# Staging the routed weights of a mixture-of-experts layer one block ahead

**Profile.** One profiled execution on the slowest core, in us unless ns is written; L12 is line 12 of the kernel. 1 busy time (PEld: TensorE's weight loads), 2 busy tenths in 40 slices (PEclk: granted clock), 3 DMA queues, 4 the chain that ended last, 5 costly groups with the idle time before them and its releaser, 6 DMA issues.

```text
span 4642.6 us, 71638 instructions; the slowest of 8 cores (4550.9 to 4642.6 us)
## 1 busy us (share of the span) xinstructions
PE 4053.0 (87%) x26658; PEld 2394.8 (52%) x26658; DVE 1584.8 (34%) x2894; ACT 1067.3 (23%) x2055; POOL 683.5 (15%) x713
## 2 busy tenths in 40 slices
PE   5789999984777778999999999998899998985788
PEld 3344444433555555656666666656565663432333
DVE  5356852004566661121121111111111212333556
ACT  2223222114666661101111111101111111110122
POOL 2100000000000002222222222221222213332000
PEclk8899999997999999999999999999999999997999
DMA  7463331325412116966966967966796148998887
GB/s 204 108 169 68 63 68 42 75 59 136 117 68 69 60 49 152 205 144 158 205 157 153 201 152 167 212 134 151 153 197 158 67 134 218 250 256 217 195 205 181
DMA packets 264225, 670.51 MB, mean 144 GB/s; under 512 B 129200, under 2 KB 139824, under 8 KB 229586
## 3 DMA queue, kind: packets, MB, share of 16 engines
q0 software_dynamic: 99120, 367.12, 40.1%
q1 hardware_dynamic: 155554, 282.04, 19.3%
q10 hardware_dynamic: 9216, 16.78, 1.0%
HBM read 1427.97 MB, written 195.04 MB: 350 GB/s over the span
## 4 chain that ended last, share of the span: by engine, by line
PE 57%; DMA 31%; issue 3%; DVE 3%; another core or an unknown queue 2%; ACT 2%; DVEq 1%; POOL 0%; SPq 0%; ACTq 0%; POOLq 0%
PE psy L1197 15%; DMA wb<-w2t,widx 15%; PE psh L1183 13%; PE psq L778 9%; PE psq L816 6%; DMA yb<-y_d,slot_i 6%; PE psw L1030 5%; DMA out<-u 3%; DMA u<-x_own 3%; PE pspt L1001 2%; PE pss L983 2%; PE psao L1015 2%; PE pssc L283 1%; PE psx L1167 1%
## 5 line engine op out<-in xcount | busy, mean ns | idle before, releaser
L1197 PE MATMUL psy<-wb,hT 128*128 128x512 bf16 x4136 | 940.6, 389 | 97.4 <-DMA wb<-w2t,widx 96.4
L1183 PE MATMUL psh<-xgT,wb 128*128 128x256 bf16 x8272 | 910.7, 273 | 0.9 <-DVE xgT L1226 0.9
L1183 PEld LDWEIGHTS psh<-xgT,wb 128*128 128x128 bf16 x8272 | 809.3, 98 | 104.6 <-issue 1.1
L1197 PEld LDWEIGHTS psy<-wb,hT 128*128 128x128 bf16 x4136 | 408.3, 100 | 609.7 <-issue 161.1
L1211 ACT ACTIVATE hT<-psh,b1r 128x256 bf16<-128x256 f32 x517 | 244.7, 473 | 1789.6 <-PE psh L1183 1789.6
L1240 DVE COPY ystg<-psy 128x512 f32<-128x512 f32 x376 | 260.1, 692 | 790.4 <-PE psy L1197 790.4
L778 PE MATMUL psq<-xnT,wbf 128*128 128x512 bf16 x2048 | 467.0, 382 | 17.3 <-DMA wbf<-wqh 17.3
L1226 DVE COPY xgT<-psx 128x1024 bf16<-128x1024 bf16 x188 | 121.4, 687 | 919.9 <-PE psx L1167 919.8
L1419 PE MATMUL psz<-w2s,hS 128*128 128x512 bf16 x1408 | 332.6, 394 | 102.7 <-DVE u L1493 58.5
L1030 PE MATMUL psw<-wo_s,aoT 128*128 128x512 bf16 x1024 | 269.1, 388 | 136.8 <-ACT sst L1097 136.8
L1405 PE MATMUL psf<-xnT,w1s 128*128 128x512 bf16 x1408 | 312.4, 385 | 32.2 <-DMA w1s<-w1sh 32.2
(11 more groups left out here) (161 smaller groups left out, 3305.0 us busy)
## 6 DMA issues: line engine op xcount, KB each, us to landing
y_d<-ystg SPq DMA_DIRECT2D x94, 1024.0 KB, 4.5
xb<-x_own SPq DMA_DIRECT2D x16, 1024.0 KB, 9.3
s_d<-sst SPq DMA_DIRECT2D x64, 256.0 KB, 2.4
acc_d<-ast SPq DMA_DIRECT2D x32, 512.0 KB, 7.5
u<-x_own SPq DMA_DIRECT2D x64, 256.0 KB, 8.0
u<-acc_d SPq DMA_DIRECT2D x64, 256.0 KB, 8.2
u<-s_d SPq DMA_DIRECT2D x64, 256.0 KB, 9.9
out<-u ACTq DMA_DIRECT2D x64, 256.0 KB, 7.8
```

What stands on the lines that cost most here:

```text
L1183: i = t.matmul(psh[gh % 3][:, :BT], wb1[g][:, dc, (fc - lo) * 128:(fc - lo + 1) * 128], xgT[:, dc, :], start=(dc == 0), stop=(dc == DC - 1))
L1197: i = t.matmul(psy[gy % 3][:], hT[:, fc, hf * 128:(hf + 1) * 128], wb2[do][:, fc, :], start=(fc == 0), stop=(fc == FCN - 1))
```

**Timings so far.**

- time, median of 3 runs: 4627.46 us (4617.49 to 5143.1)
- profiled execution, its own time: 4644.12 us
- its span (slowest core, core 4): 4642.6 us
- spans of the eight cores: 4550.9 to 4642.6 us
- PE, DVE, ACT, POOL busy: 87%, 34%, 23%, 15%
- routed stage on core 4: about 1770 to 3840 us
- TensorE waits for w2 in it: 96.4 us in 35 waits
- ScalarE copy, 128x640 bf16 (attention stage, L1082): mean 692 ns, x256
- xnT from memory, each of 4 parts: 2048 KB, median 19.8 us to landing

**Computes.**

```python
xn = _layernorm(x, axis=-1)                                   # x: (4, 4096, 2048) f32
s = attention(xn, Wq, Wk, Wv, Wo)                             # 16 heads, window 512, rope
g = _silu(_L0_ffn_ref(xn, ...))
x = x + s * g

# _L0_ffn_ref: D_MODEL, D_FF, NS, NR, KR = 2048, 1408, 2, 16, 4
h = jax.nn.relu(jnp.einsum('td,ndf->ntf', flat, shared_w1) + shared_b1[:, None, :])
shared_out = jnp.einsum('ntf,nfd->td', h, shared_w2) + shared_b2.sum(0)
scores = jax.nn.sigmoid(flat @ centroids.T) + bias
vals, idx = jax.lax.top_k(scores, KR)                         # 4 of 16 experts per token
gating = ... / clip(gating.sum(-1))
def step(acc, ew):                                            # over the 16 routed experts
    w1, b1, w2, b2, g = ew
    hj = jax.nn.relu(flat @ w1 + b1)
    yj = hj @ w2 + b2
    return (acc + yj * g[:, None], None)
```

**Change tried.** Two further sets of tiles are put in the room that `xnT` held: `st1` for all of w1, `st2` for the first two pieces of w2. For every block but the first, w1 is fetched into `st1` and copied to `wb1` by ScalarE after the last relu of the block before; the first two w2 pieces are fetched into `st2` and copied to `wb2` by VectorE after the last copy-out of the block before. The other two w2 pieces are fetched as before. A staging tile is refilled as soon as its copy has been taken. The copies are made for every block, also where the expert stays the same. Block 1 always fetches its weights. The token gather goes out two blocks ahead in the issue loop, behind the staged w1. `xnT` is read back after the last copies, one block later than before. Names of semaphores now share handles after a barrier (`at`, `end`), with the waits offset by the count that a handle has reached.

```diff
 class Ledger:
...
+    def at(self, name, value):
+        return self.sem(name), self.base[name] + value
...
+    def end(self, names):
+        self.over += [(self.h[x], self.base[x] + self.c[x]) for x in names
+                      if not x.startswith(QUEUED)]
...
-            v.memset(chg[:, 0:1], 1.0)
-            v.tensor_tensor(out=chg[:, 1:], in0=widf[:, 1:], in1=widf[:, :NBK - 1],
+            v.memset(chg[:, 0:2], 1.0)
+            v.tensor_tensor(out=chg[:, 2:], in0=widf[:, 2:], in1=widf[:, 1:NBK - 1],
                             op=ALU.not_equal)
...
-        m4 = Space(nc, FREE)
+        m4 = Space(nc, XO)
+        st1 = [m4.put(f"st1_{g}", [128, DC, 128 * (hi - lo)], BF16)
+               for g, (lo, hi) in enumerate(W1G)]
+        st2 = [m4.put(f"st2_{do}", [128, FCN, 512], BF16) for do in range(2)]
...
-            load_x(0)
-            for k in range(NBK):
-                if k >= 1:
-                    for g in range(4):
-                        g_.wait_ge(L.sem("p5_hmm"), FCN * (k - 1) + W1G[g][1])
-                        i = g_.indirect_dma_start(
-                            out=wb1[g][:].rearrange("p dc f -> p (dc f)"), out_offset=None,
-                            in_=w1t[g],
...
-                if k < NBK - 1:
-                    load_x(k + 1)
-                for do in range(4):
-                    if k >= 1:
-                        g_.wait_ge(L.sem("p5_ymm"), HB * (4 * (k - 1) + do + 1))
...
+            def stage_w1(k):
+                for g in range(4):
+                    if k >= 2:
+                        g_.wait_ge(*L.at("p5_c1", 4 * (k - 2) + g + 1))
                     i = g_.indirect_dma_start(
-                        out=wb2[do][:].rearrange("p fc d -> p (fc d)"), out_offset=None,
-                        in_=w2t[do],
+                        out=st1[g][:].rearrange("p dc f -> p (dc f)"), out_offset=None,
+                        in_=w1t[g],
...
+            load_x(0)
+            for do in range(4):
+                load_w2(0, do, wb2[do], f"p5_w2d{do}")
+            load_x(1)
+            stage_w1(1)
+            for k in range(NBK):
+                if k + 1 < NBK:
+                    for do in range(2):
+                        if k >= 1:
+                            g_.wait_ge(*L.at("p5_c2", 2 * (k - 1) + do + 1))
+                        load_w2(k + 1, do, st2[do], f"p5_s2d{do}")
+                if k + 2 < NBK:
+                    stage_w1(k + 2)
+                    load_x(k + 2)
+                if k + 1 < NBK:
+                    for do in range(2, 4):
+                        g_.wait_ge(*L.at("p5_ymm", HB * (4 * k + do + 1)))
+                        load_w2(k + 1, do, wb2[do], f"p5_w2d{do}")
...
-                    t.wait_ge(L.sem(f"p5_w1d{g}"), 16 * (k + 1))
+                    if k == 0:
+                        t.wait_ge(*L.at(f"p5_w1d{g}", 16))
+                    else:
+                        t.wait_ge(*L.at("p5_c1", 4 * (k - 1) + g + 1))
...
-                    t.wait_ge(L.sem(f"p5_w2d{do}"), 16 * (k + 1))
+                    if do >= 2 or k == 0:
+                        t.wait_ge(*L.at(f"p5_w2d{do}", 16 * (k + 1)))
+                    else:
+                        t.wait_ge(*L.at("p5_c2", 2 * (k - 1) + do + 1))
...
@@ ScalarE, after the 11 relus of block k @@
+                if k + 1 < NBK:
+                    for g in range(4):
+                        s.wait_ge(*L.at(f"p5_s1d{g}", 16 * (k + 1)))
+                        i = s.copy(out=wb1[g][:].rearrange("p dc f -> p (dc f)"),
+                                   in_=st1[g][:].rearrange("p dc f -> p (dc f)"))
+                        L.inc("p5_c1", i, 1)
...
@@ VectorE, after the 8 copies of block k @@
+                if k + 1 < NBK:
+                    for do in range(2):
+                        v.wait_ge(*L.at(f"p5_s2d{do}", 16 * (k + 1)))
+                        i = v.tensor_copy(out=wb2[do][:].rearrange("p fc d -> p (fc d)"),
+                                          in_=st2[do][:].rearrange("p fc d -> p (fc d)"))
+                        L.inc("p5_c2", i, 1)
...
@@ SyncE's queue @@
-                if k == NBK - 2:
+                if k == NBK - 1:
+                    sy.wait_ge(*L.at("p5_c1", 4 * (NBK - 1)))
+                    sy.wait_ge(*L.at("p5_c2", 2 * (NBK - 1)))
                     for g4 in range(4):
                         i = sy.dma_start(out=xnT[:, g4].rearrange("p c t -> p (c t)"),
                                          in_=xnt_d[g4 * 128:(g4 + 1) * 128, :])
```

More of the change, by code:

```diff
@@ L46 @@
 SB_HI = 229344
+QUEUED = ("c_cast", "p1_xr", "p2_w", "a_mk", "a_wo", "p5_w", "p5_s", "p5_xg", "f_w", "f_y")
 class Ledger:
@@ L53, in __init__ @@
         self.c = {}
+        self.base = {}
+        self.over = []
     def sem(self, name):
         if name not in self.h:
-            self.h[name] = self.ctx.enter_context(self.nc.semaphore(name))
+            if self.over and not name.startswith(QUEUED):
+                self.h[name], self.base[name] = self.over.pop()
+            else:
+                self.h[name] = self.ctx.enter_context(self.nc.semaphore(name))
+                self.base[name] = 0
             self.c[name] = 0
@@ L172, in _ @@
             for s in names:
-                sy.wait_ge(L.sem(s), L.n(s))
+                sy.wait_ge(*L.at(s, L.n(s)))
             sy.sem_inc(PH, 1)
         L.c["ph"] += 1
+        L.end(names)
     def prol(eng):
@@ L245, in rows @@
             def rows(tt):
-                g.wait_ge(L.sem("p1_xn"), tt + 1)
+                g.wait_ge(*L.at("p1_xn", tt + 1))
                 ot = tt - 4
@@ L278, in scores @@
             def scores(G):
-                t.wait_ge(L.sem("p1_ev"), 4 * (4 * G + 8))
+                t.wait_ge(*L.at("p1_ev", 4 * (4 * G + 8)))
                 if G >= 1:
-                    t.wait_ge(L.sem("p1_sce"), G)
+                    t.wait_ge(*L.at("p1_sce", G))
                 for dc in range(DC):
@@ L287, in scores_back @@
             def scores_back(G):
-                t.wait_ge(L.sem("p1_sce"), G + 1)
+                t.wait_ge(*L.at("p1_sce", G + 1))
                 if G >= 1:
-                    t.wait_ge(L.sem("p1_sre"), G)
+                    t.wait_ge(*L.at("p1_sre", G))
                 for j in range(4):
@@ L294, in scores_back @@
                 L.inc("p1_sct", i, 1)
-            t.wait_ge(L.sem("c_dma"), 32)
-            t.wait_ge(L.sem("c_ones"), 1)
+            t.wait_ge(*L.at("c_dma", 32))
+            t.wait_ge(*L.at("c_ones", 1))
             i = t.matmul(psbp[:], ones1[:], gbias[:], start=True, stop=True)
             L.inc("c_bp", i, 1)
-            t.wait_ge(L.sem("c_cen"), 48)
+            t.wait_ge(*L.at("c_cen", 48))
             for tt in range(NTA):
@@ L352, in evict @@
                 if ot >= 8 and ot % 4 == 0:
-                    s.wait_ge(L.sem("p1_scm"), ot // 4 - 1)
-                    s.wait_ge(L.sem("p1_xt"), ot - 4)
+                    s.wait_ge(*L.at("p1_scm", ot // 4 - 1))
+                    s.wait_ge(*L.at("p1_xt", ot - 4))
                 for q in range(4):
                     gk = tt * 4 + q
-                    s.wait_ge(L.sem("p1_tr"), gk + 1)
+                    s.wait_ge(*L.at("p1_tr", gk + 1))
                     i = s.copy(out=dstT(tt, q),
@@ L367, in scores_row @@
             def scores_row(G):
-                s.wait_ge(L.sem("p1_sct"), G + 1)
+                s.wait_ge(*L.at("p1_sct", G + 1))
                 i = s.copy(out=sraw[:, 4 * G:4 * G + 4, :], in_=psst[:])
                 L.inc("p1_sre", i, 1)
-            s.wait_ge(L.sem("c_eps"), 1)
-            s.wait_ge(L.sem("c_bp"), 1)
+            s.wait_ge(*L.at("c_eps", 1))
+            s.wait_ge(*L.at("c_bp", 1))
             i = s.copy(out=bplane[:], in_=psbp[:])
@@ L737, in _ @@
             prol(v)
-            v.wait_ge(L.sem("p2_tb"), 32)
+            v.wait_ge(*L.at("p2_tb", 32))
             steps = route(v)
@@ L760, in free @@
                 if j < NG:
-                    t.wait_ge(L.sem("p2_ev"), j + 1)
+                    t.wait_ge(*L.at("p2_ev", j + 1))
                 else:
-                    t.wait_ge(L.sem("p2v_ev"), j - NG + 1)
+                    t.wait_ge(*L.at("p2v_ev", j - NG + 1))
             def swap(j):
-                t.wait_ge(L.sem("p2_ev"), j + 1)
+                t.wait_ge(*L.at("p2_ev", j + 1))
                 if j >= 2:
-                    t.wait_ge(L.sem("p2_t2"), j - 1)
+                    t.wait_ge(*L.at("p2_t2", j - 1))
                 i = t.matmul(pshf[j % 2][:], p128b[:], qab[j % 2][:], start=True, stop=True)
@@ L822, in _ @@
                         if part == 0:
-                            t.wait_ge(L.sem("r_b1d"), 16)
-                            t.wait_ge(L.sem("r_ohe"), 1)
-                            t.wait_ge(L.sem("r_tok"), 1)
+                            t.wait_ge(*L.at("r_b1d", 16))
+                            t.wait_ge(*L.at("r_ohe", 1))
+                            t.wait_ge(*L.at("r_tok", 1))
                         else:
```

(40 more changed lines are left out.)

182 lines of the change are left out of this document (90 added, 92 removed).

**After the run.** Run time went up by 2.6%.

The changed kernel took 4719.84, 4748.72 and 4757.88 us where the kernel before took 4617.49 and 4627.46 us: a ratio of 1.026 (95% interval 1.015 to 1.036), so it is slower, and whether by over 2% is not settled. Run again later, beside the kernel before, it took 4744.14 and 4763.85 us against 4636.68 to 4660.25 us.

The account below looks back on a forecast made before the run. TensorE was taken to bound the routed stage. 4627 - 125 (waits removed) + 125 (new gather waits) + 25 (start and xnT load) gave about 4652 us; predicted 4650 us, range 4570 to 4735.

Parts of the forecast that it names:

- the two costs of the sum: Added to 4627 - 125 us: 125 us for gather waits at expert changes, 15 us for block 1's reload and later gather.
- The bound: Routed stage: TensorE bounds it, a block taking about 40.9 us from start to start where nothing is waited for.
- That they would all go: At about 14 expert changes, w2 waits and lower-clock matmuls lose some 125 us; all taken as removed.
- The copies hidden: Staging copies stay hidden: ScalarE's 22,528 elements take at most 24 us, under the 26 us available; VectorE has a whole block.
- The new wait for the gather: At each expert change, the gather behind staged w1 costs a wait of about 9 us; 14 x 9 = 125 us back.
- the strongest case against it: y's stores and other cores' loads stretch the gather's 43 us to 50; each change waits 16 us: about 4750 us.
- The landing time: Gather behind w1: 16 us from first w1 issue to its issue, 26.6 us more to its landing, 43 us together.
- The start: Start of the routed stage: block 1's forced reload and the later gather there cost an estimated 15 us.
- The later load of xnT: Before the shared stage, loading xnT later costs up to 10 us.

**Why the prediction was wrong.**

The forecast was 4650 us, no change, with a range up to 4735 us. The kernel took 4627 x 1.026 = about 4747 us, 2.6% slower.

- **The main cause.** In the one GpSimd queue the token gather, which fetches a block's token rows, was issued behind the four staged w1 pieces, 5.8 MB, less than half a block before its transposes need it. On core 4 TensorE waited 219.9 us for it, 161.7 of them in the loop, and each of the 14 later changes of expert cost 13.3 us against 8.9 us before. With nothing changed but the order of the issues, the gather first, the kernel took 4596 to 4619 us where the changed one took 4744 and 4764, and 0.991 of the time before. The second cause is the forced fetch of block 1's weights: with it gone as well the kernel took 4534 to 4558 us.
- **The steps that failed** are the two costs of the sum: 125 us for waits for the gather, which came to 187 us in the loop (blocks 3 to 46) of the slowest core, and 15 us for the start of the stage (blocks 0 to 3), which came to 63 us. The next points take the steps one by one.
- **The bound was right.** A block takes 40.87 us where nothing is waited for. The other 125 us of core 4's 43 blocks went at the changes of expert: 85.9 us in waits for w2, the rest in slower matmuls behind them. That they would all go was right too: the waits for w2 are 0 on core 4 in the changed kernel and at most 4.4 us on any core in its two traces, and in the kernel with the gather first the loop is within 17 us of its matmuls on core 4, and within 42 on every core.
- **The copies hidden: right.** The four ScalarE copies take 19.24 us a block (at most 24 us were forecast), the two VectorE copies 3.2 us. With them in place blocks take 40.9 us and the clock is 1.00.
- **The new wait for the gather: the mechanism was right, its cost too small.** The forecast took 43 us from the first w1 issue to the gather's landing, and so 9 us of wait at each of 14 changes, 125 us in all, which would have cancelled the gain. The first w1 did go out 4 us into the second-layer matmuls, and the gather 15 us later, close to the 16 of the forecast. But TensorE could take the gather 39.8 to 52.8 us after the first w1 issue, 45.7 on average, and the waits came to 11.5 us a change on core 4, 161.7 in all (111 to 162 us on the eight cores, 134 on average). The other 25 us of the 187 are matmuls that were slower behind each stop; every core has 22 to 29 us of that. The forecast took such a loss off with the waits for w2, and put none of it back with the waits for the gather. It had named a landing after 50 us, 16 us of wait a change, as the strongest case against it; the loop came between the two, 13.3 us a change on core 4.
- **The landing time.** The one that was read in the kernel before was no outlier: at its 14 changes the gather landed 17.7 to 30.4 us after its issue, 24.4 on average, and 26.6 was taken. In the changed kernel it was there 21 to 37 us after its issue, 30 on average. Whether y's stores or the other cores' loads made it later was not tested. The Trainium skill says in "DMA: Bandwidth & Descriptors", section "Anatomy of one DMA — SWDGE (gpsimd) path", that a semaphore wait is taken by the issuing engine before dispatch and that the DMA engines only work off their queues. The trace agrees: the gather's issue began 0.3 us after that of the last w1 piece had ended, and the rows were there only some 30 us later; moved ahead of w1 but issued within 2 us of the same time, it was not waited for in the loop.
- **The start was sized at 15 us and took 63 us.** The forecast saw the forced fetch, and gave 15 us for it with no sum behind the figure. Block 0 fetches w2, block 1 a whole set by force, and on cores 2, 4 and 6 block 2 changes the expert: three sets in a row, with a queue that is full from the first. On core 4 TensorE waited 12.7 and 34.9 us for gathers there, and 18.4 us for relus that stood behind ScalarE's copies of weights not yet landed. From block 0 to block 3 core 4 took 198.0 us against 135.2. With the gather first it took 203.8 us all the same; without the fetch, 129.4 us. An estimate from the kernel before, where full DMA engines moved 200 GB/s in this stage, is 58 us for the set's 11.5 MB.
- **The later load of xnT was sized at up to 10 us and took 1.2 us.**
- **The clock.** It was 0.95 over the changed loop and 0.98 before, since TensorE stopped longer. That shows in the 25 us of the 187, and is not a cause of its own: with the copies and without the stops it was 1.00.

Summed on core 4: +62.8 us at the start, +61.7 us in the loop, +3.5 us at the two ends, and -23.4 us in the shared experts, which the change doesn't touch. That stage was 14 to 48 us shorter on cores 4 to 7, 15 us longer on core 2, and within 5 us of before on the other three; why is not explained. It is luck that it hid part of the miss.

**What to carry to other kernels.**

When loads are moved earlier in a queue, list every other load of that queue and how long before its use it now goes out: a 1 MB gather that was on time behind 5.8 MB of weights with a block of lead was some 11 us late with half a block. Put the small transfer that is needed first ahead of the large one; here that order alone turned +2.6% into -0.9%. Ask of a staging copy what its first filling costs: reading 11.5 MB again that already lay in the working set cost 63 us, and copying it on the chip cost nothing that could be seen. Price a stop of TensorE with the slower matmuls behind it: here that was 25 us on top of 162. And when a forecast rests on a landing time out of the trace before, give it a range: here even the mean of 14 landings, 24 us, would have been 6 us short of what the changed kernel had.

**What the runs showed of the hardware.**

**GpSimd's issues stand still while VectorE copies from SBUF to SBUF in bf16.** The changed kernel's timeline:

```profile
2444.34 3.15 DVE L1295 COPY wb<-st 128x5632 bf16<-128x5632 bf16 x2
2444.64 2.98 POOL L1149 DMA_INDIRECT xg<-xnr_d,tok_s  x1 [0.30 <-issue]
...
2447.92 1.00 POOL L1166 DMA_INDIRECT wb<-w2t,widx  x1 [0.30 <-issue]
```

The issue takes 0.95 us elsewhere; this one began 0.3 us after VectorE's copies and ended 0.1 us after them. On average the gather's issue went from 951 to 1500 ns. "SBUF — State Buffer" of the Trainium skill, section "SBUF: two separate sides", says that a VectorE operation in a two-port mode and GpSimd take a shared port pair by exclusive lock, whole instructions at a time; the trace agrees. TensorE waited mostly for the gather's first half, and after it at most 1.1 us more for the second, so this lock is a small part of the 13 us at a change.

**Copy rates.** VectorE copied 5632 bf16 elements a partition in 1.62 us (0.29 ns each), ScalarE 6144 in 5.31 us (0.86 ns each). ScalarE's rate from SBUF is below the 1.08 ns that its 640-element copy gave as a bound.

**The clock of a loop without stops.** With the gather first in the loop only, cores 0 and 4 of one execution gave (window, length, busy us of PE, PEld, DVE, ACT, POOL, then granted clock, DMA share, GB/s):

```profile
2300.00:2500.00 200.00, 197.17 (x1433) 136.13 (x1432) 53.82 (x66) 111.32 (x74) 55.97 (x48) 0.97 0.82 181
...
3500.00:3700.00 200.00, 197.18 (x1453) 135.27 (x1452) 54.23 (x68) 121.13 (x75) 55.55 (x48) 1.00 0.21 75
```

```profile
2300.00:2500.00 200.00, 196.04 (x1449) 135.84 (x1457) 55.35 (x68) 116.43 (x75) 57.11 (x50) 1.00 0.87 187
```

Core 0, and the rest of its die, ran most blocks in 42.2 us at a clock of 0.97 while weights were fetched and in 40.9 us at 1.00 once they were not; core 4 on the other die had 1.00 throughout. In the later set, with the gather first at the start as well, core 0 ran most blocks in 40.9 us too. So it is not the kernel alone, and what sets it is open.
